# Three query/key stores per batch in place of six, and a routing table cleared in slabs of 256 rows per expert

### What does this kernel compute?

```python
x = L0_attn_x                                   # 16 batches x 256 tokens x 128
x = x + 0.5 * ffn(layernorm(x))                 # softmax attention (16 heads of 8, causal) + MoE
x = x + linear_attn(layernorm(x))               # elu+1 features, causal cumulative sums, 16 heads of 8
x = x + 0.5 * ffn(layernorm(x))                 # the same ffn again

def moe_ff(x, ...):                             # inside ffn, after the attention
    scores = xf @ gate_w                        # 8 experts, top 2 of them per token
    h = silu(xf @ w1[e]) * (xf @ w2[e]);  out_e = h @ w3[e]
    out = sum over the two chosen experts of weight * out_e
```

### What does the change do?

The six pieces of a batch now lie side by side for each of the 128 partitions, in slots 0 to 5 of `qk_d[b]`: k low, q high, k high, q high, k high, q low. The odd slots are q's three rows, the even ones k's. One DMA on ACT's queue writes slots 1 to 4 from `qk_hi`, which it reads twice, in all phases (the linear one too); SP's queue writes the two low pieces. `load` reads the same bytes as before in the same number of DMAs, from other addresses. The clears leave the front: after `load_experts` come three slabs of 8 DMAs (256 rows of each expert, 130 KB each), then after the load of each batch b = 3 to 15 slab b, and at last one DMA for the 5888 rows behind the eighth expert's. SP waits for a slab to land before it issues the next. `scatter` of batch b waits for slab b.

```diff
-STORES = 16 * 6
+STORES = 16 * 3
-ZR = 15
-ZU = 5
-ZN = -(-ROWS // (ZR * P))
+ZU = 2
+SLABS = CAP // TS
+SLAB = 16 * E
-        qk_d = nc.dram_tensor("qk_d", [B, 2, G * GH, 3, HD, T * P], F16).ap()
+        qk_d = nc.dram_tensor("qk_d", [B, P, 6, T * P], F16).ap()
...
                 sc.wait_ge(ph["hi_in"], ph["n"] * B + b + 1)
-                for k in range(2):
-                    nc.scalar.dma_start(qk_d[b, k, :, 0, :, :], qk_hi[:, b % RB, k, :])\
-                        .then_inc(ph["stored"][b % RB], 16)
+                nc.scalar.dma_start(qk_d[b, :, 1:5, :].rearrange("p (a k) m -> p a (k m)", a=2),
+                                    qk_hi[:, b % RB, :, :].rearrange("p k m -> p (k m)").unsqueeze(1)
+                                    .to_broadcast([P, 2, 2 * T * P])).then_inc(ph["stored"][b % RB], 16)
...
                 qk_high(ph, b)
-                if ph["soft"]:
-                    store_high(ph, b)
+                store_high(ph, b)
...
-                    if ph is phases[0] and b == 0:
-                        gp.wait_ge(blank, 16 * ZN)
+                    if ph is phases[0]:
+                        gp.wait_ge(blank, SLAB * (b + 1))
...
+            def clear_slab(n):
+
+                sy.wait_ge(blank, SLAB * n)
+                for e in range(E):
+                    row = e * CAP + n * TS
+                    sy.dma_start(xs[row:row + TS, :].rearrange("(p r) d -> p (r d)", p=P), zeros[:, :])\
                         .then_inc(blank, 16)
+
+            def clear_rest():
+
+                sy.wait_ge(blank, SLAB * SLABS)
+                rest = xs[E * CAP:ROWS, :].rearrange("(p a r) d -> p a (r d)", p=P, r=ZU)
...
-                own = () if ph["soft"] else ((0, qk_hi),)
-                for k, parts in ((0, ((1, qk_hi), (2, qk_lo))), (1, ((1, qk_lo), (2, qk_hi)))):
-                    for r, src in own + parts:
-                        sy.dma_start(qk_d[b, k, :, r, :, :], src[:, ring, k, :]).then_inc(ph["stored"][ring], 16)
+                for k, slot_no in ((0, 5), (1, 0)):
+                    sy.dma_start(qk_d[b, :, slot_no, :], qk_lo[:, ring, k, :]).then_inc(ph["stored"][ring], 16)
...
-                    if ph is phases[0] and b % 2:
-                        clear_rows([b // 2])
...
                 if ph is phases[0]:
                     load_experts()
-                    clear_rows(range(B // 2, ZN))
+                    for n in range(RB):
+                        clear_slab(n)
                 for b in range(RB, B):
                     load(ph, b)
+                    if ph is phases[0]:
+                        clear_slab(b)
+                if ph is phases[0]:
+                    clear_rest()
```

More of the change, by code:

```diff
@@ L1489, in _ @@
             load_tokens(1, slice(STATS[0][-1] // T + 1, B))
[L1490 to L1498, removed]
-                        .then_inc(blank, 16)
+            def clear_slab(n):
[3 more added lines that the diff above has]
+                    sy.dma_start(xs[row:row + TS, :].rearrange("(p r) d -> p (r d)", p=P), zeros[:, :])\
+                        .then_inc(blank, 16)
+            def clear_rest():
+                sy.wait_ge(blank, SLAB * SLABS)
+                rest = xs[E * CAP:ROWS, :].rearrange("(p a r) d -> p a (r d)", p=P, r=ZU)
+                sy.dma_start(rest, zeros[:, :].unsqueeze(1).to_broadcast([P, (ROWS - E * CAP) // (P * ZU), ZU * RW]))\
+                    .then_inc(blank, 16)
             def load_experts():
@@ L1531, in load @@
                     sy.dma_start(qst[rows, ring, :, j, :],
-                                 qk_d[b, 0].rearrange("(g j) r d m -> j (r d) g m", j=GH)[j])\
+                                 qk_d[b].rearrange("(g j d) (r k) m -> k j (d r) g m", j=GH, d=HD, k=2)[1, j])\
                         .then_inc(ph["loaded"][ring], 16)
-                sy.dma_start(kst[0:KR, ring, :, :], qk_d[b, 1].rearrange("(g j) r d m -> (j r d) g m", j=GH))\
+                sy.dma_start(kst[0:KR, ring, :, :], qk_d[b].rearrange("(g j d) (r k) m -> k (j d r) g m", j=GH, d=HD, k=2)[0])\
                     .then_inc(ph["loaded"][ring], 16)
@@ L1566, in experts @@
                 sy.wait_ge(m["tabled"], 1)
+                sy.wait_ge(blank, SLAB * SLABS + 16)
                 sy.wait_ge(ph["scattered"], 16 * 2 * NT)
```

### What did one profiled run look like?

One profiled execution on the slowest core, in us unless ns is written; L12 is line 12 of the kernel. 1 busy time (PEld: TensorE's weight loads), 2 busy tenths in 40 slices (PEclk: granted clock), 3 DMA queues, 4 the chain that ended last, 5 costly groups with the idle time before them and its releaser, 6 DMA issues.

```text
span 1398.8 us, 33588 instructions
## 1 busy us (share of the span) xinstructions
PE 1026.4 (73%) x11495; PEld 763.0 (55%) x11644; DVE 1078.8 (77%) x2383; ACT 768.5 (55%) x1170; POOL 549.5 (39%) x787
## 2 busy tenths in 40 slices
PE   2659688888862999466688876598888888559980
PEld 1537466666641666344355554466666666436660
DVE  5539599999985888588577776589999999558875
ACT  1228577777761555233455542288787778425550
POOL 2300245555564566311023321003555555636661
PEclk9869899999985999768888887899999999669995
DMA  3779411111001232234212102501111101023326
GB/s 95 218 219 358 132 36 40 43 46 46 29 20 42 84 87 83 83 91 128 74 56 62 51 27 76 151 18 37 48 46 42 44 29 32 18 62 87 91 68 190
DMA packets 147684, 111.58 MB, mean 80 GB/s; under 512 B 16240, under 2 KB 134512, under 8 KB 147568
## 3 DMA queue, kind: packets, MB, share of 16 engines
q1 hardware_dynamic: 129264, 87.09, 21.6%
q0 software_dynamic: 9088, 18.76, 4.0%
q10 hardware_dynamic: 9216, 4.20, 1.1%
HBM read 43.49 MB, written 59.82 MB: 74 GB/s over the span
## 4 chain that ended last, share of the span: by engine, by line
DVE 33%; issue 19%; PE 14%; ACT 10%; SPq 9%; POOL 8%; DMA 4%; DVEq 1%; ACTq 1%; POOLq 0%
DVE negm L1022 6%; SPq L1519 5%; POOL ys L1425 4%; DVE negm L1026 3%; DVE p_lo L1265 3%; ACT pf L839 2%; SPq L1498 2%; DVE x_all L980 2%; DVE pf L1272 2%; PE banks L422 2%; DVE p_lo L1034 2%; PE banks L457 2%; ACT p_hi L713 2%; DVE p_lo L1038 2%; DMA qk_d<-p_hi 2%
## 5 line engine op out<-in xcount | busy, mean ns | idle before, releaser
L696 ACT ACTIVATE pf<-banks 128x1536 f32<-128x1536 f32 x128 | 185.7, 1451 | 118.7 <-PE banks L444 93.1
L1034 DVE TENSOR_TENSOR p_lo<-pf,p_hi 128x1536 f16<-128x1536 f32 x128 | 223.8, 1749 | 7.8 <-ACT p_hi L713 6.8
L1402 POOL TENSOR_SCALAR rs<-mv 128x2 f32<-128x2 f32 x32 | 43.9, 1371 | 390.3 <-DVE mv L1087 307.2
L1425 POOL DMA_INDIRECT ys<-y_out,dest x156 | 151.2, 969 | 116.0 <-ACT y_out L845 91.0
L713 ACT CAST p_hi<-pf 128x1536 f16<-128x1536 f32 x128 | 188.7, 1474 | 2.0
L1376 POOL DMA_INDIRECT xs<-n_all,slot x128 | 167.1, 1306 | 54.6 <-issue 37.6
L1022 DVE TENSOR_REDUCE negm<-banks 128x4 f16<-128x1024 f32 x128 | 155.9, 1218 | 33.3 <-PE banks L422 24.1
L422 PE MATMUL banks<-kst,qst 96*128 96x128 f16 x1536 | 133.1, 224 | 48.1 <-DVE negm L1022 18.9
L444 PEld LDWEIGHTS banks<-ident,negm 128*128 128x128 f16 x1536 | 122.6, 100 | 83.3 <-issue 11.1
L437 PE MATMUL banks<-qst,kst 96*128 96x512 f16 x384 | 152.4, 397 | 7.9 <-ACT pf L696 7.9
L444 PE MATMUL banks<-ident,negm 128*128 128x128 f16 x1536 | 153.5, 224 | 0.3 <-issue 0.2
(11 more groups left out here) (197 smaller groups left out, 2486.8 us busy)
## 6 DMA issues: line engine op xcount, KB each, us to landing
xs<-zeros SPq DMA_DIRECT2D x20, 975.0 KB, 11.7
x_nats<-xs SPq DMA_DIRECT2D x78, 130.0 KB
qst<-qk_d SPq DMA_DIRECT2D x192, 48.0 KB
kst<-qk_d SPq DMA_DIRECT2D x48, 192.0 KB
qk_d<-p_hi SPq DMA_DIRECT2D x128, 64.0 KB, 2.1
pf<-ys SPq DMA_DIRECT2D x32, 256.0 KB, 3.2
v_hl<-v_all SPq DMA_DIRECT2D x48, 136.0 KB
qk_d<-p_lo SPq DMA_DIRECT2D x96, 64.0 KB, 2.1
```

The lines of the kernel that those rows point to most:

```text
L696: nc.scalar.activation(pf[:, g % 2, :, :, :].rearrange(flat), banks_t[:, :, :].rearrange("p a b -> p (a b)"), ACT.Exp, scale=HD ** -0.5).t ...
L1034: nc.vector.tensor_tensor(lo, pf[:, g % 2, :, :, :].rearrange(flat), hi, ALU.subtract)\
L1425: nc.gpsimd.indirect_dma_start(ys, bass.IndirectOffsetOnAxis(ap=dest[:, t % YB, h:h + 1], axis=0), y_out[:, t % YB, h, :], None).then_inc( ...
```

### How fast was the old version?

| | |
|---|---|
| median of 3 runs | 1403.02 us (1400.39 to 1404.61) |
| profiled execution | 1400.57 us, span 1398.8 us |
| PE busy | 1026.4 us (73%) |
| DVE busy | 1078.8 us (77%) |
| ACT busy | 768.5 us (55%) |
| POOL busy | 549.5 us (39%) |
| DMA queue q1 (SP's) | 129264 packets, 87.09 MB |
| DMA queue q10 | 9216 packets, 4.20 MB |
| clears `xs<-zeros` | 20 of 975 KB, 1 of 130 KB |
| stores `qk_d<-p_hi`, `qk_d<-p_lo` | 128 and 96 on SP, 64 on ACT, 64 KB each |

### Faster or slower?

The kernel now needs 4.2% less time.

The changed kernel takes 1343.14 us (median of 4 runs, 1337.64 to 1346.17) against 1401.7 us before in the same comparison: ratio 0.9576, 95% interval 0.954 to 0.9613, 59 us less. A later comparison of five rounds gave 1340.86 us and 0.9575 (0.9554 to 0.9596). The forecast was 1347 us, its range 1337 to 1366.

The account below looks back on a forecast made before the run. SP issuing its stores was taken to end both softmax fronts, and its clears to delay batch 3's load. Gains of 25.2 + 15.8 + 13.9 + 1.0 = 55.9 us off 1400.57, with 2.45 carried along, gave 1347 us, range 1337 to 1366.

Parts of the forecast that it names:

- Third front: Softmax front before the third attention: fewer store issues bring the first exponential from 909.4 to 893.6 us, gain 15.8 us.
- DVE's 1.98 us per batch: Softmax fronts: DVE's own four steps become the bound at 1.98 us per batch, with PE close behind.
- The ring's waits: Softmax fronts: early loads hold SP 2.95 us and delay stores; waits of nothing to 3 us, 1.3 added per front.
- the stores don't end it: End of the third front: SP's last store lands at 890.9 us, before the first exponential at 893.6.
- First front: Softmax front of phase 0: fewer store issues and no clears bring the first exponential from 101.7 to 76.5, gain 25.2 us.
- The issue time: SP's and ACT's queues: 0.64 us per SP issue, also for slab DMAs; 0.6 us for ACT's doubled store.
- The wait for batch 3: First attention: batch 3's load lands by 110 us, PE wants it at 116.5; the wait goes, gain 13.9 us.
- Rival B: Batch 3's load: the wait stays in part, as each slab must land before the next; up to 1361 us, chance 0.09.
- The linear front: Front before the linear attention: 2.1 us saved at SP's end, 1.1 lost to ACT's additional issues, net 1 us.
- A: Softmax fronts: they gain less, as PE falls to its lower clock, 11 to 16 us; about 1360 us, chance 0.18.
- C: SP's queue in the first attention: slabs make every batch wait for its load, slower than before, about 1405 us; chance 0.02.
- D: Softmax fronts: they end where they ended, something else held them; only 13.9 us gained, 1389 us, chance 0.03.

Follow-up runs that it names:

- E1: The changed kernel's stores with the large clears and their places as before (some in the first front, 13 ahead of batch 3's load): 1362.0 us, ratio 0.9718.
- E2: The changed kernel's clears in slabs, with the six stores per batch and their layout as before: 1376.8 us, ratio 0.9813.
- E10: The changed kernel unaltered, timed again in five rounds: 1340.9 us, ratio 0.9575.
- E5: The changed kernel unaltered, run once more: 1348.0 us, one run.
- E3: The changed kernel with six stores of 64 KB per batch again, written into the new layout: 1352.4 us, ratio 0.9643.
- E4: The changed kernel with the linear phase's doubled store issued by SP instead of ACT: 1340.4 us, ratio 0.9546.
- E8: The changed kernel with all 21 large clears between the weights and batch 3's load instead of slabs: 1368.6 us, ratio 0.9756.
- E9: The changed kernel with all 21 large clears in one row behind batch 3's load instead of slabs: 1370.4 us, ratio 0.9755.
- E6: The changed kernel with the early loads' 18 DMAs spread over batches 4 to 15 instead of six in a row: 1337.9 us, ratio 0.9532.
- E7: The changed kernel with the early loads spread and the linear phase's doubled store on SP: 1337.0 us, ratio 0.9549.

### Why was the prediction right?

**The place of the bounds** was read rightly: with the number and form of the stores changed alone (E1) the third front fell by 17.6 us, and with the clears changed alone (E2) not at all.

**Third front.** 15.8 forecast, 17.0 measured. DVE's 1.98 us per batch was 1.9. The ring's waits were 1.3 in the sum, and 5.3 in the trace; but ACT then works off what piled up at 1.3 us per batch, faster than the 1.5 I took, since its issue takes 0.38 and not 0.6. That the two errors cancel is luck. So is part of "the stores don't end it": in E10, where the clock was granted at 1.00 at the end of the third front, the first exponential did wait for a store's landing (38.3 us in all). The sum for the end of the low part of batch 15 is 885.9 less 40.1 us, the gains ahead of it (the text names 41): 845.8, and it came at 846.0.

**First front.** 25.2 forecast, 29.2 measured, 25.8 and 26.7 in the other two traces of the same kernel (101.7 less 75.9 and 75.0). The clock was the term mis-sized, and misplaced: I added 1.9 us for a low one to the batches. Without them my low part of batch 15 ended at 66.9, and in the three traces it ended at 67.1, 67.8 and 68.0. The clock counts behind this point, where I took 7.7 us at any clock. Here are the stretches from there to the first exponential, of the changed kernel and of E5:

```profile
67.13:72.51 5.38, 4.21 (x47) 3.08 (x49) 3.73 (x6) 0.00 (x0) 0.00 (x0) 1.00 0.87 256
```

```profile
67.84:75.91 8.07, 6.90 (x45) 4.63 (x47) 3.73 (x6) 0.00 (x1) 0.00 (x0) 0.60 0.91 293
```

ACT waits for PE there. The stretch took 5.4 us at a granted clock of 1.00, 7.0 at 0.76 (E10) and 8.1 at 0.60 (E5). In the third front the same stretch took 8.0 us at 0.57, 8.1 at 0.61 (E5) and 5.6 at 1.00 (E10). "Nobody waits for them there, they only held SP and the DMA engines" is half right: the clears held the stores on their way too, and E2 shows 11.9 us for the clears alone.

**The issue time** is the step that was wrong in kind. I priced each store at the 0.60 us that it took before and let the number do all. E3 shows that more than half of the third front's gain is the form; by my arithmetic E3's third front would have gained nothing. The slabs' DMAs, priced at 0.64 too, took 0.74 each in the first three slabs with their waits, and 0.5 to 0.7 later.

**The wait for batch 3.** 13.9 forecast, 13.6 measured; the load left at 96 to 98, at the early end of my 98 to 102, and PE asked at about 111. Rival B didn't happen: SP's two waits for a slab's landing came to 5.4 us.

**The linear front.** +1 forecast, -3.5 in the first profile. The wait for the last store went as said (ACT's last wait there is for PE). ACT's issue costs about 1 us, as taken (E5 against E4). The rest goes with PE's clock, which I had left out of this front; in E5 the front was 0.7 us longer than before, and in E1, with the same instructions, 1.9 us shorter. So the net gain of 1 us is neither shown nor excluded.

**Rivals.** A didn't come about: the clock granted over the batches of the first front (from 45 us to the last low part) was 0.85 to 1.00 in the three traces, and a low one took back 2 to 4 us behind them, not 11 to 16. In the linear front, which A didn't name, 3.5 us were lost against before. C's place was right to look at: the slabs are issued in 4 to 5.6 us where SP had 16 to spare. D didn't happen.

The rule of the Trainium skill ("DMA: Bandwidth & Descriptors", Anatomy of one DMA) gives an estimate of 2.3 us for each transfer of this size, for the path of GpSimd's DMAs. On SP's queue nothing adds up like that: eight issued one behind another are through SP in 5.3 us, and three slabs, the first two landed, in 17.8. Its advice to join small transfers (the same page, Rules for kernel authors) is borne out for the stores (7.7 us in the third front). For the clears it is not: 20 DMAs of 975 KB in a row cost 25 to 27 us more than 128 pieces of 130 KB in the gaps and one of 2990 KB at the end (E8, E9).

### What carries over to other kernels?

When a DMA queue's issue time bounds a loop, look at the form of each issue as well as at their number: a layout that lets a store write 128 rows in place of 16 x 8 gave about as much in the third front (9.3 us) as halving the number of stores did (7.7). Bulk work that nobody waits for soon did best here in small pieces, one set behind each load that is waited for, with the consumer waiting for its piece only; moved out of the front in one block, it took back more than its removal gave. Price a stretch in which PE has gaps with its clock as a range: the same instructions took 98.8 and 104.2 us here, and the step between a front and its attention 5.4 and 8.1. Before a gain is put down to a change, look at which stretch it lies in.

### What did the runs show of the hardware?

- The issue of a 64 KB store took a median of 0.60 us with a destination of 16 x 8 x 256 (the kernel before) and 0.43 with 128 x 256 (E3 and the changed kernel); on ACT's queue a doubled store of 256 KB (128 x 2 x 512) took 0.37, and landed in 2.3 us, where the 64 KB ones of the same kernel took 1.8.
- Beside 975 KB clears the issue of the same store rose from a median of 0.44 to 0.59 us, and the landing from 2.2 to 2.9; the issue of a `qst` load rose from 0.38 to 0.88 (E1 against the changed kernel).
- The granted clock over the same instructions was 0.65 to 0.79 in the linear front of different executions, and 0.78 to 1.00 in the first from 45 us on. PE's stretch from a softmax front's last low part to the first exponential took 5.4 us at 1.00 (the changed kernel and E8) and 7.9 to 8.1 at 0.57 to 0.61 (E5, E6, E7, E9).
